# Local attention in a four-block network: inverse norms of the queries multiplied in ahead of the scores

### What is the reference?

```python
q = l2norm(q) * qs                  # t / clip(norm(t), 1e-12)
k = l2norm(k) * ksc
q, k = rotary_xpos(q, k)
...
bq = q.reshape(b, h, w, WINDOW, d) * QK_SCALE
sim = jnp.einsum('bhwid,bhwjd->bhwij', bq, bk)
sim = jnp.where(mask, -jnp.finfo(sim.dtype).max, sim)
attn = jax.nn.softmax(sim, axis=-1)
out = jnp.einsum('bhwij,bhwjd->bhwid', attn, bv)
...
x = x + o @ wo
...                                 # shift, layer norm, w1, gelu gate, w2
```

### Which lines change?

The queries are multiplied by their inverse norms too, by the same GpSimd operation as the keys, so all four transposes wait for such a product. The maxima are written negated straight into the bias of the exponentials, and the exponentials have no scale operand. The tables of all engines and all blocks are set anew; only a few of their lines are shown.

```diff
 def qk_t(c):                       # TensorE
     def stage(i, p):
-        if c % 2:
-            since(pe, s_kn, i, T, c // 2 + 1)
-        else:
-            since(pe, s_sum, i, CH, c + 1)
+        since(pe, s_kn, i, CH, c + 1)
...
 def inverse(i, p):                 # VectorE
...
-    since(dve, s_exp, i - 2, CH)
-    since(dve, s_kn, i - 2, T)
+    since(dve, s_kn, i - 2, CH)
...
 def maxima(c):                     # VectorE
     def stage(i, p):
         since(dve, s_S, i, CH, c + 1)
-        nc.vector.tensor_reduce(mx[:, p, c, :], sbank[c % 2][:, :]...,
-                                axis=AX_X, op=ALU.max, negate=True).then_inc(s_mx, 1)
-        since(dve, s_mx, i, CH, c + 1)
-        since(dve, s_rn, i)
-        nc.vector.tensor_tensor(negm[:, p, c, :], mx[:, p, c, :],
-                                rn[:, p, 2 * j, :]...[:, :, odd],
-                                ALU.mult).then_inc(s_negm, 1)
+        since(dve, s_exp, i - 2, CH, c + 1)
+        nc.vector.tensor_reduce(negm[:, p, c, :], sbank[c % 2][:, :]...,
+                                axis=AX_X, op=ALU.max, negate=True).then_inc(s_negm, 1)
...
-def unit_keys(t):                  # GpSimd
+def unit(c):
     def stage(i, p):
-        c = 2 * t + 1
         since(pool, s_rn, i)
         since(pool, s_sum, i, CH, c + 1)
         nc.gpsimd.tensor_tensor(qk[:, p, c, :, :], qk[:, p, c, :, :],
                                 rn[:, p, c, :].unsqueeze(2).to_broadcast([P, H1, DH1]), ALU.mult).then_inc(s_kn, 1)
...
 nc.scalar.activation(probs[:, c, k, :], sbank[c % 2][:, k * P:(k + 1) * P], ACT.Exp,   # ScalarE
                      bias=negm[:, p, c, k:k + 1],
-                     scale=rn[:, p, 2 * j, 2 * k + odd:2 * k + odd + 1],
                      accum_out=rsum[:, p, c, k:k + 1])
...
-            (qk_t(0), 0, (321, 342, 356, 372, 437, 453, 465, 480,)),
+            (qk_t(0), 0, (335, 351, 368, 387, 444, 458, 473, 490,)),
-            (inverse, 0, (187, 207, 226, 244, 295, 304, 328, 336,)),
+            (inverse, 0, (189, 207, 226, 243, 292, 304, 323, 339,)),
-            (unit_keys(0), 0, (110, 119, 131, 140, 165, 171, 185, 192,)),
+            (unit(0), 0, (109, 120, 134, 146, 171, 181, 194, 205,)),
```

### Where does the old version spend its time?

How to read it: one execution, slowest core, us unless ns; L and a number is a source line. 1 busy time by engine, 2 the same in 40 slices (tenths; PEclk the granted TensorE clock), 3 DMA queues, 4 the chain that set the end, 5 groups by cost and what they waited for, 6 DMA issues and landing times.

```text
span 392.9 us, 8457 instructions; the slowest of 8 cores (388.3 to 392.9 us)
## 1 busy us (share of the span) xinstructions
PE 337.3 (86%) x2962; PEld 250.1 (64%) x2962; DVE 273.5 (70%) x680; ACT 261.3 (67%) x632; POOL 193.6 (49%) x222
## 2 busy tenths in 40 slices
PE   6797898999999998868886888989788798898995
PEld 2455565767766565545664656779665576686894
DVE  5636474667666577778988889444789999773265
ACT  2202453658786798675896999887335998988743
POOL 4225452753447254367565747442466767644220
PEclk9599999999999999887886999999999989999999
DMA  5434201020007300004002010120201140011001
GB/s 134 114 82 91 77 30 59 3 69 14 3 8 225 78 0 3 0 13 147 15 15 67 30 43 3 41 43 2 88 2 42 40 109 3 2 42 42 3 3 53
DMA packets 17105, 18.03 MB, mean 46 GB/s; under 512 B 3886, under 2 KB 13736, under 8 KB 17064
## 3 DMA queue, kind: packets, MB, share of 16 engines
q1 hardware_dynamic: 16824, 17.30, 16.1%
q10 hardware_dynamic: 240, 0.20, 0.3%
HBM read 7.46 MB, written 0.52 MB: 20 GB/s over the span
## 4 chain that ended last, share of the span: by engine, by line
PE 42%; DVE 23%; issue 12%; POOL 8%; ACT 6%; SPq 4%; DMA 3%; DVEq 0%; POOLq 0%; ACTq 0%
DVE l_mx L2127 4%; PE bank L1787 3%; PE bank L1978 3%; SPq L250 3%; DVE l_ra L2093 3%; DVE l_rb L2097 3%; PE bank L1871 2%; DVE l_qkT L2119 2%; PE bank L1888 2%; PE bank L1927 2%; ACT l_probs L2342 2%; PE bank L175 2%; PE bank L1841 2%; DVE l_ss L2102 2%; PE bank L485 2%
## 5 line engine op out<-in xcount | busy, mean ns | idle before, releaser
L2342 ACT ACTIVATE l_probs<-bank,l_negm,l_rn 128x128 f32<-128x128 f32 x128 | 56.7, 464 | 3.2 <-DVE l_negm L2131 3.0
L2237 POOL TENSOR_TENSOR l_qk<-l_ra,l_rb 128x512 f32<-128x512 f32 x32 | 40.7, 1278 | 17.9 <-DVE l_rb L2097 17.8
L2253 POOL TENSOR_TENSOR l_probs<-l_probs,l_rec 128x512 f32<-128x512 f32 x32 | 33.0, 1040 | 30.6 <-DVE l_rec L2139 30.5
L753 POOL TENSOR_SCALAR_AFFINE_SELECT a_probs<-a_probs 128x512 f32<-128x512 f32 x48 | 29.6, 634 | 33.7 <-ACT a_probs L839 33.5
L670 DVE TENSOR_REDUCE a_negm<-bank 128x2 fp32r<-128x512 f32 (+1 forms) x48 | 32.2, 688 | 19.3 <-PE bank L427 12.7
L1787 PE MATMUL bank<-l_wsplit,l_hsplit 128*128 128x512 f32 x96 | 33.0, 465 | 6.4 <-DVE l_rb L2097 5.5
L839 ACT ACTIVATE a_probs<-bank 128x512 f32<-128x512 f32 x48 | 26.8, 590 | 7.5 <-PE bank L464 7.2
L1841 PE MATMUL bank<-ident,l_qk 128*128 128x128 f32 x128 | 21.0, 290 | 11.0 <-DVE l_qkT L2119 10.8
L2127 DVE TENSOR_REDUCE l_mx<-bank 128x4 f32<-128x512 f32 x32 | 21.8, 680 | 10.1 <-PE bank L1871 10.1
L2342 ACT ACTIVATION_READ_ACCUMULATOR l_probs<-bank,l_negm,l_rn 128x1 f32 x128 | 27.0, 211 | 0.0
L1787 PEld LDWEIGHTS bank<-l_wsplit,l_hsplit 128*128 128x128 f32 x96 | 18.9, 219 | 12.4 <-DVE l_rb L2097 7.1
(11 more groups left out here) (271 smaller groups left out, 935.7 us busy)
## 6 DMA issues: line engine op xcount, KB each, us to landing
l_hv<-l_hsplit SPq DMA_DIRECT2D x8, 256.0 KB, 2.3
l_ve<-l_v SPq DMA_DIRECT2D x8, 256.0 KB, 3.2
a_k_dense<-a_qk_halves SPq DMA_DIRECT2D x12, 128.0 KB
l_wqkv<-in_wqkv SPq DMA_DIRECT2D x2, 768.0 KB, 5.7
a_q_apart<-a_qk_halves SPq DMA_DIRECT2D x42, 32.0 KB
l_hs<-l_h SPq DMA_DIRECT2D x8, 128.0 KB, 2.0
l_ve<-l_v SPq DMA_DIRECT2D x8, 128.0 KB, 3.1
l_w<-in_w SPq DMA_DIRECT2D x2, 341.0 KB, 5.1
```

The source lines that it names most:

```text
L753: nc.gpsimd.affine_select(heads, heads, [[0, QUAD], [later, P]], ALU.is_ge, 0.0, base=0, channel_multiplier=-later).then_inc(s_keep, 1)
L2237: nc.gpsimd.tensor_tensor(qk[:, p, c, :, :], ra[:, c % 2, :, :], rb[:, c % 2, :, :], ALU.add).then_inc(s_sum, 1)
L2253: nc.gpsimd.tensor_tensor(probs[:, c, :, :], probs[:, c, :, :], rec[:, p, c, :].unsqueeze(2).to_broadcast([P, PAIRS, P]), ALU.mult).then_i ...
L2342: last = nc.scalar.activation(probs[:, c, k, :], sbank[c % 2][:, k * P:(k + 1) * P], ACT.Exp, bias=negm[:, p, c, k:k + 1], scale=rn[:, p, ...
```

### How fast was the old version?

| what | us |
|---|---|
| time, median of 3 runs | 396.78 (395.78 to 397.68) |
| profiled execution, its own time | 394.64 |
| its span on the slowest core | 392.9 |
| TensorE matmul busy | 337.3 (86%) |
| VectorE busy | 273.5 (70%) |
| ScalarE busy | 261.3 (67%) |
| GpSimd busy | 193.6 (49%) |

### What was expected?

VectorE and ScalarE were taken to bound the local block, with room on GpSimd. Gains of 5 us (products) and 2 (scale operand), less 3 (later queries), made 4 us: 392.8 us, range 387 to 398.5.

### What happened to the run time?

The kernel now needs 1.7% less time.

The changed kernel takes 390.34 us (median of 4 runs; one of them, disturbed by a slower clock, reached 411.54, and such runs are left out of all ratios and of all medians over spans), against 396.88 us before: a ratio of 0.9828, 95% interval 0.9803 to 0.9854. That is a gain of 6.5 us; 4 were forecast.

The account below looks back on a forecast made before the run.

Parts of the forecast that it names:

- VectorE and ScalarE taken as the bound: Local block: VectorE busy up to 37.47 and ScalarE 36.45 of 40 us, so they bound it; GpSimd has room.
- VectorE's products: Local block, between maxima and exponentials: 32 removed products, 354 ns each, 11.3 us in all, 5 us gained on the path.
- The scale operand: ScalarE's 128 exponentials lose it: perhaps 87 ns each, 11 us in all, but only 2 us gained on the path.
- The later queries: Query transposes wait for inverse norms and GpSimd products, about 2 us more per unit, mostly hidden; 3 us lost.
- The new tables: Reset engine orders elsewhere than the local block: counted as nothing, with an uncertainty of some 2 us.
- The strongest way to the slower side: Transposes queue behind inverse norms; 2 us for each of 8 units exposed in over half: about 401 us; slower 0.18.

### Why the forecast held, and which of its terms did not

The main cause of the gain is the 32 small products that VectorE no longer runs between the maxima and the exponentials, and of these the time they spent blocked behind GpSimd. Put back alone into the changed kernel, they cost 9.0 us (399.39 against 390.34 us). An instruction in the same place that reads one tile and never waits costs 1.1 us (391.46 us); the other 7.9 us are the waiting. In the kernel before, and with the products put back, all those that took over 0.25 us, 234 of 512 on the eight cores, ended 15 to 25 ns after a GpSimd instruction that was running when they began, while the one-tile instruction took 157 to 159 ns in all 256 places. The Trainium skill, "SBUF — State Buffer", section "Who interferes with whom", states that a VectorE instruction with two SBUF inputs contends with a GpSimd instruction that reads SBUF, while tensor_reduce never does on trn2. By that rule the product waits and its replacement does not; the traces agree, with 161 to 1197 ns on the slowest core for the one and 157 to 158 ns for the other.

These 9.0 us are the products' price in the new order, with twice as many GpSimd products beside them; taking them alone out of the kernel before was not tried.

Point by point:

- **VectorE and ScalarE taken as the bound: too simple.** TensorE was left out, though it was busy 36.07 us of 40 in the very stretch where ScalarE had 36.45. Over the whole span, the chain that ended last ran for 42% on TensorE, 23% on VectorE and 6% on ScalarE before, and for 52, 17 and 5% after.
- **VectorE's products, counted at 5 us on the path: too little, 9.0 measured.** The step read the mean of 354 ns as the instruction's cost and took the half of its 11.3 us that fell where VectorE was nearly full. The row of that line has a median of 169 ns and a longest of 1197: the mean hides a wait for another engine. And it counted only VectorE's load, where the product was also the last step before ScalarE could begin: with it put back, the exponentials waited 9.2 us for it, with the one-tile instruction 3.5.
- **The scale operand, counted at 2 us: somewhat too little, 3.3 measured.** With the operand put back alone the kernel took 393.65 us. The comparison of two other activations gave 87 ns for the operand; the exponentials themselves fell from 464 to 382, 82 ns, and the start-to-start distance inside a group of four, on core 0, from 437 to 344 ns, 93 ns. The Trainium skill, "ScalarE: Activation LUTs", section "What ACT_TABLE_LOAD costs", states that each [128,1] pointer operand adds about 93 ns to an ACTIVATE. The distance agrees with it; the duration moved by 11 ns less.
- **The later queries, counted at 3 us lost: close in size, 3.5 measured.** Without the GpSimd products of the queries and their wait the kernel took 386.84 us. Whether it is the wait, as the step said, or GpSimd's added load was not separated.
- **The new tables, counted at nothing within 2 us: wrong, in both directions.** With the operations of before they make the kernel slower, 403.64 against 396.88 us, because the local block starts 6 us later. The new operations, placed by hand into the old order, were slower still: 411.84 us, and TensorE stood for 14.0 us of 70 waiting for the GpSimd products.
- **The strongest way to the slower side came true in the old order.** It said that all transposes queue behind the inverse norms and that this is exposed in over half of the units, giving 401 us. With the new operations in the old order the transposes do wait, and the kernel took 411.84 us; the longest wait, 6.2 us, was for a product that stood on GpSimd behind another unit's work, which the prediction did not name. In the changed kernel the same waits come to 4.3 us in the same stretch. Which of the reset tables avoids the rest was not separated.

The sum came out near the truth because errors cancelled, and that is luck. By the times, the three prices measured one at a time give 9.0 + 3.3 - 3.5 = 8.8 us; in the new order the whole exchange of operations is worth 403.64 - 390.34 = 13.3; and the new order takes 6.8 back. 13.3 - 6.8 is the 6.5 measured. Whether the 4.5 us between 8.8 and 13.3 belong to the removals together is not shown: by the span of the median core of the eight, the changed kernel has 385.4 us, with the products put back 395.0, with the scale operand 390.0, without the query products 383.6 and with all operations of before 398.4. That makes 9.6 + 4.6 - 1.8 = 12.4 of 13.0, so nearly nothing is left over. Whether the late start could be had back with another order of the earlier blocks was not tried.

### What carries over to other kernels?

When a tiny instruction has a mean far above its median, look at what ran on the neighbouring engine at that moment: a 128 by 4 product of two tiles that took 0.16 us alone took up to 1.2 us beside GpSimd's work, and it stood on the way from the maxima to the exponentials. Moving or removing it is one way out; a one-input instruction may be another, where it can do the job. Here it cost 1.1 us in place of 9.0, but it stood in for a product by ones; the product of the kernel before, by the inverse norms, needs its second input. And a change of operations is not to be judged in the old order of the engines, nor a new order by the old operations: each alone made this kernel slower, by 15 us in the one placement tried and by 7 us, and together they made it 6.5 us faster.

### What was not expected of the hardware?

- A VectorE product of two tiles with 4 elements in a row took 161 ns, but up to 1197 ns (slowest core) when a GpSimd instruction was running as it began, and it then ended 15 to 25 ns after that instruction. A VectorE reduction of one tile took 157 to 159 ns in all 256 places of the eight cores, GpSimd at work or not. Whether it is the number of inputs or the kind of operation that decides was not separated here.
- The scale operand of an exponential of 128x128 costs 82 ns of its duration, and 93 ns of the distance to the next one, which on core 0 is 436.7 ns with it and 344.0 without.
